# Attention and gated FFN on eight cores: other places for the weight folds, ScalarE for the evictions of (q WK), another buffer for chunk 3 of x

### Which function is being tuned?

```python
Q = x @ WQ.T + bQ                                   # x: 2 x 4096 x 2048, 16 heads of 128
K = (x @ WK.T + bK);  V = (x @ WV.T + bV)           # 4 groups of 128 each
K, V = tile(K, R), tile(V, R)                       # R = 4, up to 2048 columns
scores = einsum('btd,bsd->bts', Q, K)               # over all heads together
attn = softmax(where(causal, -inf, scores)) / sqrt(128)
x = layernorm(x + (attn @ V) @ proj)
g = (x @ gate_w.T) * gate_s;  u = (x @ up_w.T) * up_s
x = layernorm(x + ((silu(g) * u) @ down_w.T) * down_s)
```

### Which lines change?

Four things are done. Chunk 3 of x goes into buffer 0, which chunk 0 leaves, once its V and the copy of the own rows are done; chunks 4 to 7 then alternate the other way round. The folds between the V groups stand in other places, behind the turns, and five of them instead of six come before stg5 and stg6 are retired. All eight evictions of (q WK) go to ScalarE. The last folds stand inside `query_keys`, after every second eviction, and none is left for the place before `values(0)`.

```diff
@@ -132,7 +132,7 @@
     xown = sb("xown", [CT, 512], BF16, 16)
     xown4 = [sb("xown4", [CT, 128], BF16, 192), sb("xown5", [CT, 128], BF16, 196)]
     xch = [sb("xch%d" % i, [CT, 512], BF16, kb) for i, kb in enumerate((32, 48, 128))]
-    XB = [0, 1, 2, 1, 0, 1, 0, 1]
+    XB = [0, 1, 2, 0, 1, 0, 1, 0]
 
 
     stg = [sb("stg%d" % i, [4, 512], F32, kb) for i, kb in enumerate((168, 176, 184, 112, 120, 0, 8))]
@@ -367,14 +367,15 @@
     k_outer(0, cuts0, 0)
     k_outer(1, [0, 4, 8, 12, 16], 4)
     v_outer(0, 0)
+    load_x(3, [t_kv[0], t_own[0]])
     for b in range(5):
         stage(b, t_wv[15])
 
     t_bqc = P.ve(lambda e: e.tensor_reduce(bqc[:], bq16[:], axis=AX.X, op=OP.add), [t_c["bq16"]])
     t_wkn = None
     for j in range(1, HI):
-        if 1 < j < 5:
-            u = (None, None, 1, 0, 3)[j]
+        if 2 < j < 5:
+            u = (None, None, None, 1, 3)[j]
             load_x(j + 1, [t_kv[u], t_own[u]])
         if j > 1:
             for dq in range(4):
@@ -422,7 +423,6 @@
     t_qw = t_qb = None
     t1 = P.ve(lambda e: e.tensor_copy(bkh[:, :, 0], bkc[:]), [t_c["bkc"]])
     t_bkh = P.ve(lambda e: e.tensor_sub(bkh[:, :, 1], bkc[:], bkh[:, :, 0]), [t1])
-    t_qw2 = []
 
     def query_keys():
 
@@ -446,14 +446,10 @@
                         [bf[bk], *t_wkn, t_qT[6], t_qT[7]] if d % 2 == 0 and g == 0 else (),
                         d % 2 == 1 and g == 3)
             dst = qw[:, 2 * h:2 * h + 2, :].rearrange("p d t -> p (d t)")
-            if h % 2 == 0:
-                t_a = bf[bk] = P.se(lambda e, dst=dst, bk=bk: e.activation(
-                    out=dst, in_=bank[bk][:], func=AF.Copy), [tm, t_sc["l"]])
-            else:
-                t_b = bf[bk] = P.ve(lambda e, dst=dst, bk=bk: e.tensor_copy(dst, bank[bk][:]),
-                                    [tm, t_sc["l"]])
-        t_qw = t_a
-        t_qw2.append(t_b)
+            t_qw = bf[bk] = P.se(lambda e, dst=dst, bk=bk: e.activation(
+                out=dst, in_=bank[bk][:], func=AF.Copy), [tm, t_sc["l"]])
+            if h % 2 == 1 and staged:
+                folds(1)
     t_z = [None] * NT
     t_zn = [None] * NT
     t_x1b = [None] * NT
@@ -499,7 +495,7 @@
                     tm = P.pe(lambda e, c=c, ct=ct, bk=bk: e.matmul(
                         bank[bk][:], qw[:, ct, (i - HI) * 128:(i - HI + 1) * 128], xch[XB[c]][:, ct, :],
                         start=(ct == 0), stop=(ct == CT - 1 and c < i)),
-                        [bf[bk], t_qw, *t_qw2, t_x[c][15]] if ct == 0 else (), ct == CT - 1 and c < i)
+                        [bf[bk], t_qw, t_x[c][15]] if ct == 0 else (), ct == CT - 1 and c < i)
             if c == i:
                 tm = P.pe(lambda e, bk=bk: e.matmul(
                     bank[bk][:], idb[:], msk[:], start=False, stop=True), [t_c["msk"], t_c["idb"]], True)
@@ -713,49 +709,47 @@
     softmax(3)
     folds(1)
     q_tile(4, 1)
+    turn_ahead(3)
     folds(1)
-    turn_ahead(3)
     v_group(6, 1, 0)
-    folds(1)
     values(3)
     scores(2)
     softmax(2)
     folds(1)
     v_group(6, 2, 1)
-    folds(1)
     turn_z(3)
     turn_ahead(2)
+    folds(2)
     v_group(6, 3, 0)
-    folds(1)
     retire(5, 6)
     values(2)
     scores(1)
     softmax(1)
     folds(1)
     q_tile(6, 1)
-    folds(1)
     turn_z(2)
     turn_ahead(1)
+    folds(1)
     v_group(7, 0, 0)
     folds(1)
     values(1)
     q_tile(7, 1)
     scores(0)
     softmax(0)
+    turn_z(1)
     folds(1)
-    turn_z(1)
     v_group(7, 1, 0)
+    turn_ahead(0)
     folds(1)
-    turn_ahead(0)
     t_wkn = [P.dma("gpsimd", lambda e, h=h: e.dma_start(
         out=wkn[:, 2 * h:2 * h + 2, :], in_=wknd[:, 2 * h:2 * h + 2, :]), "wkn%d" % h,
         [t_stg[5], t_stg[6]]) for h in range(2)]
     v_group(7, 2, 1)
-    folds(len(staged))
     values(0)
     v_group(7, 3, 0)
     turn_z(0)
     query_keys()
+    folds(len(staged))
     load_xq(0)
     load_xq(1)
```

### What did one profiled run look like?

The page is one execution under the profiler, slowest core; times in us unless marked ns, Lnnn a source line. Parts: engine busy times, 40 slices in busy tenths (PEclk is TensorE's granted clock), DMA queues, the critical chain, the costliest instruction groups (busy, mean ns, idle before and its releaser), DMA issues.

```text
span 1316.3 us, 15247 instructions; the slowest of 8 cores (1310.7 to 1316.3 us)
## 1 busy us (share of the span) xinstructions
PE 1269.5 (96%) x6304; PEld 592.2 (45%) x6304; DVE 330.0 (25%) x531; ACT 172.4 (13%) x261; POOL 72.8 (6%) x138
## 2 busy tenths in 40 slices
PE   4999999979999999999999999999999999999997
PEld 1444445544444444444444444444444444444444
DVE  0043443544777110111011101111110031040435
ACT  0100002213646111101110111001110000000001
POOL 2110010000000000000100000000000000000000
PEclk8999999989999999999999999999999999999999
DMA  9999987461966354453984344343403446464444
GB/s 135 177 271 255 230 218 199 166 155 64 162 227 188 65 96 80 81 96 64 155 145 85 64 85 76 68 92 65 79 18 87 89 80 136 73 152 81 96 136 192
DMA packets 33460, 164.00 MB, mean 125 GB/s; under 512 B 3952, under 2 KB 4080, under 8 KB 20208
## 3 DMA queue, kind: packets, MB, share of 16 engines
q0 software_dynamic: 19296, 94.38, 42.4%
q1 hardware_dynamic: 13808, 67.30, 15.0%
q10 hardware_dynamic: 288, 1.34, 0.3%
HBM read 240.61 MB, written 16.78 MB: 196 GB/s over the span
## 4 chain that ended last, share of the span: by engine, by line
PE 90%; DMA 6%; DVE 2%; issue 1%; ACT 0%; POOL 0%; DVEq 0%; ACTq 0%; POOLq 0%; SPq 0%
PE pb L688 46%; PE pb L862 23%; PE pb L297 7%; PE pb L292 4%; DMA xch<-xT 3%; PE pb L493 2%; PE pb L566 2%; PE pb L608 2%; DMA wk<-wkd 1%; PE pb L355 1%; DMA stg<-prd 1%; PE pb L340 1%; PE pb L499 1%; PE pb L442 1%; PE pb L539 1%
## 5 line engine op out<-in xcount | busy, mean ns | idle before, releaser
L688 PE MATMUL pb<-x1T,gu 128*128 128x512 bf16 x2816 | 609.1, 379 | 0.0
L688 PEld LDWEIGHTS pb<-x1T,gu 128*128 128x128 bf16 x2816 | 275.3, 98 | 331.1
L862 PE MATMUL pb<-dT,hT 128*128 128x512 bf16 (+2 forms) x1436 | 304.3, 375 | 0.4 <-DVE hT L706 0.4
L862 PEld LDWEIGHTS pb<-dT,hT 128*128 128x128 bf16 x1436 | 140.1, 98 | 164.8 <-issue 0.9
L706 DVE SCALAR_TENSOR_TENSOR hT<-pb,usc,sil 128x512 bf16<-128x512 f32 x88 | 66.1, 751 | 515.8 <-PE pb L688 515.8
L700 ACT ACTIVATE sil<-pb,gsc 128x512 f32<-128x512 f32 x88 | 60.5, 687 | 513.0 <-PE pb L688 512.9
L297 PE MATMUL pb<-wv,xch 128*128 128x512 bf16 x512 | 112.6, 379 | 0.0
L292 PE MATMUL pb<-xch,wk 128*128 128x512 bf16 x384 | 91.1, 399 | 20.9 <-DMA xch<-xT 20.9
L297 PEld LDWEIGHTS pb<-wv,xch 128*128 128x128 bf16 x512 | 49.8, 98 | 59.0
L890 DVE SCALAR_TENSOR_TENSOR y<-pb,dsb 128x512 f32<-128x512 f32 x32 | 22.1, 692 | 216.3 <-PE pb L862 216.1
L292 PEld LDWEIGHTS pb<-xch,wk 128*128 128x128 bf16 x384 | 38.5, 102 | 72.3 <-issue 32.2
(11 more groups left out here) (88 smaller groups left out, 439.4 us busy)
## 6 DMA issues: line engine op xcount, KB each, us to landing
gu<-gud POOLq DMA_DIRECT2D x46, 1024.0 KB, 9.3
dT<-dnd POOLq DMA_DIRECT2D x44, 512.0 KB, 5.9
stg<-wqd SPq DMA_DIRECT2D x16, 1024.0 KB, 23.2
stg<-prd SPq DMA_DIRECT2D x16, 1024.0 KB, 7.1
xch<-xT POOLq DMA_DIRECT2D x31, 512.0 KB, 17.4
y<-xq SPq DMA_DIRECT2D x8, 1024.0 KB, 7.9
x1fd<-y SPq DMA_DIRECT2D x8, 1024.0 KB, 6.1
x1r<-x1fd SPq DMA_DIRECT2D x4, 2048.0 KB, 15.3
```

Source lines behind the costliest of these rows:

```text
L688: tm = P.pe(lambda e, ct=ct: e.matmul(bank[bk][:], gu[s][:, w, ct, :], x1T[tch][:, ct, :], start=(ct == 0), stop=(ct == CT - 1)), [tg, bf[ ...
L862: return P.pe(lambda e: e.matmul(bank[tt if bk is None else bk][:, 0:hi - lo], hT[tt // 4][:, it, (tt % 4) * 128:(tt % 4 + 1) * 128], dT[s ...
```

### How long did it take before?

| what | value |
| --- | --- |
| time, median of 3 runs | 1319.91 us (1318.91 to 1320.41) |
| the profiled execution's own time | 1317.86 us |
| its span on the slowest core | 1316.3 us (cores 1310.7 to 1316.3) |
| TensorE busy | 1269.5 us, 96% |
| VectorE, ScalarE busy | 330.0 us, 172.4 us |
| TensorE busy, 80 to 120 us | 38.04 of 40 us, granted clock 0.96, DMA share 1.02 |
| TensorE busy, 120 to 200 us | 80.00 of 80 us |
| TensorE busy, 260 to 280 us | 14.58 of 20 us, DMA share 0.83 |
| TensorE busy, 280 to 300 us | 16.63 of 20 us, granted clock 0.83 |
| a fold on VectorE | 1.22 us and 0.69 us |
| (q WK) on TensorE | 8.57 us, evictions 0.60 us on ScalarE, 0.69 us on VectorE |

### What was expected?

TensorE is busy 96% of the span, so only its attention-stage waits can be won: 3.8 us at chunk 3, 1.9 at the turns, most of 8.3 becoming a wait for wkn. About 2 us off: 1317.4 us, range 1312.5 to 1321.0.

### Faster or slower?

New time over old: 0.9977, so close to no change.

The changed kernel took 1316.10 us (median of nine executions) where the kernel before, timed beside it, took 1318.91 us: the ratio is 0.9977 with a 95% interval of 0.9966 to 0.9988, so 2.8 us faster, between 1.6 and 4.5.

A forecast was written before the change was run, and what follows sets the result against it.

The forecast's parts named there:

- Chunk 3 of x: Attention stage: the late load of chunk 3 costs TensorE about 3.8 us; loaded early into buffer 0, all 3.8 return.
- two likely classes: Whole kernel: faster by over 0.2%, chance 0.45, or within 0.2%, chance 0.45; slower had 0.10.
- Competition of the loads: DMA engines: the early chunk only slows weight loads and gains nothing; wkn lands at about 285 us, time 1321.7.
- Turns: TensorE's 2.8 us wait at L539 for zT: with the fold behind the copy, 1.9 us comes off.
- The load of WK: Before (q WK): wkn issued about 261.4, landing about 281.5; most of the 8.3 us wait becomes a wait for wkn.
- Evictions on ScalarE: In (q WK): eight evictions of 0.6 us each on ScalarE fit under 8.6 us of matmuls.
- The sum: Whole kernel: about 2 us off, perhaps 3 if the loads share the DMA engines better, giving 1317.4 us.

### Why was the prediction right, and where its terms were off?

The forecast was 1317.4 us, a gain of 2 to 3 us; measured were 1316.10 us and a gain of 2.8. The forecast was counted from 1319.91 us, and the kernel before took 1318.91 when timed beside the changed one, which makes 1.0 of the 1.3 us between forecast and result. By its interval (0.12% to 0.34% faster) the measurement does not tell the forecast's two likely classes, faster by over 0.2% and within 0.2%, apart.

The main cause of this small gain is that an 8 us wait was exchanged for another. Moving the last fold took away TensorE's wait for the copy of Z (8.3 us on the slowest core), but the load of WK for (q WK) can start only once two staging buffers are folded, and the change moved the fold that frees the second one from behind a V group to behind a turn further on (a turn is a transposition on TensorE with VectorE's copy into zT behind it). In the mean of the cores that load landed at 278.7 us instead of 276.6, while the V matmuls before (q WK) ended 5.3 us earlier. TensorE then waited 9.3 to 11.8 us, by core, for that load. With this single fold put back behind the V group and all else as in the change, the kernel took 1309.94 us instead of 1316.10, and (q WK) began 0.14 us after the load had landed. That is the number that shows it.

**Chunk 3 of x.** It was said that the late load of this chunk cost 3.8 us and that all of it would come back. All of it came back: the stretch that holds it is 138.1 us (138.2 on one core), which is what its matmuls need without a pause, ten groups of 13.81 us. But the term was mis-sized: it cost 1.3 to 3.9 us, 2.2 us in the mean of the cores, and the early chunk alone made the kernel 2.2 us faster (1316.58 against 1318.82). The 3.8 us held a wait of 2.0 us and matmuls at a granted clock of 0.60 in the 3 us after it, and in this execution the drop came only on the core that had been read. In the profiled executions of the two other kernels with the late chunk it came on four cores and on two (stretches of 142.1 to 142.9 us), so how many cores pay it changes from one execution to the next.

**Competition of the loads.** The forecast named as the one way to a slower kernel that the early chunk would only slow the weight loads. They were slowed: VectorE's waits for pieces of WQ grew from 3.5 to 26.1 us on the slowest cores, from 6.1 to 25.2 in the mean of all. Here they are on the slowest core, before and after, in the view of VectorE's waits:

```profile
DVE stg L260 <- DMA stg<-wqd: 3.5, 2, 3.1
```

```profile
DVE stg L260 <- DMA stg<-wqd: 26.1, 9, 4.5
```

But no work of TensorE stood behind them. On the slowest core it was busy for 120.00 of 120 us between 80 and 200 us, so the danger was real and off the path.

**Turns.** The wait of 2.8 us for the copy into zT was forecast to fall by 1.9 us, once no fold stood ahead of that copy on VectorE. It fell to a wait of 0.7 us for ScalarE, and the stretch by 2.7 us in the mean of the cores, 2.1 us on the core that was read. The rest is again clock: on four cores of the kernel before, the V group after the wait took 4.5 to 5.1 us instead of 3.45, at a granted clock that had fallen to about 0.50 (1.2 GHz). That VectorE takes its work in order is what makes a fold ahead of a small copy so dear: the copy of 0.42 us ended 2.4 us after the fold had begun. The Trainium skill, PSUM — Partial Sum Buffer, section "Engine vs sequencer instructions", says that the queue of VectorE is strictly first in, first out; the traces here agree.

**The load of WK.** Forecast: issue at 261.4 us, landing at 281.5, (q WK) from 281.7. Measured on the slowest core: 260.7, 280.5 and 280.6. This step carried the forecast. It rests on which fold frees which buffer: in both kernels it is the ninth fold of this stage, which follows from the order in which the folds use the buffers, and the lines of the diff do not say that moving this fold delays another load. Its size was right to about 1 us.

**Evictions on ScalarE.** The evictions, the copies of (q WK) out of PSUM, were said to fit under the matmuls. They did: ScalarE took 0.60 us for each and TensorE's stretch from the first to the last matmul of (q WK) was 8.9 us in the mean after and 8.7 us before. The ScalarE part was not run by itself; nothing in the traces gives it a share of the time.

**The sum.** In the mean of the cores: 2.2 us won at chunk 3, 2.7 at the turns, 3.2 lost before (q WK), together 1.7, and 0.7 from start and end, which vary from execution to execution. The forecast, read from one core, had 3.8 and 1.9 won and 3.7 lost: the first too large by 1.6 us, the second too small by 0.8, the loss too large by 0.5, which nearly cancelled. That the sum came out so close is luck in part; the mechanism, a wait for wkn in place of the wait for the copy of Z, is not. The parts do not add up in the measured times either: chunk 3 alone gained 2.2 us, the last fold and the evictions alone 3.9, and the whole change 2.8, since moving the other folds gave back more before (q WK) than it won at the turns. That is a comparison of two kernels with the late chunk: with the other folds moved as well the time was 1319.27 us, without that 1314.93. The forecast had the later load in its sum, but it did not weigh the moved folds by themselves: that they cost more than they win was not seen.

**What stays open.** Why the same load of wkn took 16.7 us on one core and 19.3 on another in the same execution was not tried. The share of the turns was not run alone either; it is read from the traces. And the early chunk with the last fold and the evictions, all other folds left in place, was not run.

### What carries over to other kernels?

Before moving a step that frees a buffer, list what waits for that buffer, and not only the next load of the same kind: here the place of one fold was worth 5 to 6 us, twice the whole change. When a wait is taken away, look up the time at which the next input of the same instruction arrives, since the gain ends there. Take the size of a term from all cores, because one core may have lost its clock where others had not, and from more than one execution, because the number of such cores changes.

### What did the runs show of the hardware?

Short idle times of TensorE cost more than their length on some cores and not on others. After a wait of 2.8 us the granted clock was 0.50 for about 3 us on the slowest core of the kernel with only chunk 3 changed (the next V group took 4.72 us), and it stayed at 1.00 on core 1 of the kernel before with the same wait (3.45 us). The length of the wait alone does not decide it: in the kernel with only the last fold and the evictions moved, a wait of 2.2 us on core 6 left the clock at 0.50, and one of 3.6 us on core 2 left it at 1.00. After the wait of 11.8 us before (q WK) in the changed kernel it stayed at 0.50 until about 284 us:

```profile
270.00:280.00 10.00, 0.00 (x0) 0.00 (x0) 2.05 (x3) 0.00 (x0) 0.00 (x0) 0.57 0.94 186
280.00:282.00 2.00, 1.42 (x7) 1.05 (x8) 1.21 (x2) 0.00 (x0) 0.00 (x0) 0.50 0.00 0
282.00:284.00 2.00, 2.00 (x12) 1.43 (x10) 0.00 (x0) 0.60 (x1) 0.00 (x0) 0.50 0.11 25
284.00:286.00 2.00, 2.00 (x15) 1.60 (x14) 0.00 (x0) 0.98 (x2) 0.00 (x0) 0.74 1.03 340
286.00:290.00 4.00, 4.00 (x38) 3.47 (x37) 0.00 (x0) 2.62 (x6) 0.00 (x0) 1.00 0.90 317
```

These are windows of the changed kernel on its slowest core, columns as above. The number of matmuls in 2 us goes from 12 at clock 0.50 to about 19 at 1.00. The Trainium skill, TensorE: Matmul & The Clock Gate, section "What's actually happening", gives two states of this clock, 1.2 and 2.4 GHz; the stretches here agree, with 0.50 and 1.00 and mixtures only where a stretch spans the change.
